# A two-layer graph network on one core: nodes numbered along a partition, statistics of the start two groups ahead, one power a step

## The chip, the cores and the metric

One NeuronCore of a Trainium2 chip runs the whole kernel. The metric is the time of one execution on the device in microseconds (us); three runs of the kernel before gave a median of 1169.79 us (1169.4 to 1181.62).

## The reference

Both layers work on the same `x` of 8192 nodes with 128 features and the same `adj`, an 8192 x 8192 matrix of 0 and 1 in int32 in which an entry is 1 with probability 0.000488 (four neighbours a node on average).

```python
h = jnp.maximum(_layernorm(x), 0.0)
x = x + L0(h, adj, W, a)
h = jnp.maximum(_layernorm(x), 0.0)
x = x + L1(h, adj, Wq, Wk)

def L0(x, adj, W, a):
    h = x @ W
    e = (h @ a[:D, 0])[:, None] + (h @ a[D:, 0])[None, :]
    e = jnp.where(e > 0, e, 0.01 * e)
    attention = softmax(jnp.where(adj > 0, e, -1e12), axis=1)
    return elu(attention @ h)

def L1(features, adj, Wq, Wk):
    Qn, Kn = cos_normalize(features @ Wq.T), cos_normalize(features @ Wk.T)
    att = softmax(jnp.where(adj > 0, Kn @ Qn.T, -9e15), axis=1)
    prop = att @ features
    has = (adj.sum(axis=1) > 0)[:, None]
    prop = has * prop + (1 - has) * features
    return 0.5 * prop + 0.5 * features
```

## The kernel before

The 8192 nodes are cut into T = 64 tiles of P = 128. Node 128t+p lies in partition p of tile t. The kernel uses that almost all of `adj` is zero: it reads the matrix once (268 MB), makes a list of the edges of each tile, and gathers only the rows of the neighbours.

**The start (layer 0 without the edges).** The tiles go through in 16 groups of 4 (`GROUP`). For each group VectorE (`front`) takes mean and variance (L1189, L1202), POOL raises variance + eps to the power -0.5 (`rsqrt_var`, L778), VectorE multiplies that with the negative mean (`nmr`, L1193), ScalarE forms the normalized row (`norm_relu`, L903), TensorE turns it (L1033), VectorE copies it out of PSUM (L1198), TensorE multiplies by W (L1041), ScalarE stages the result with its logit (`stage_h`, L911 and L914), and SyncE stores it to a table in DRAM, `rows0`, with 132 floats a row (`store_h`, L726). POOL also adds up the normalized rows (`add_h0`, L784), from which a matmul over all partitions makes the column mean that a node without neighbours needs (L1076). In between SyncE starts the first 7 loads of `adj`; from group 8 on ScalarE and TensorE also work on the first four of them.

**The pass over adj (steps 0 to 71).** A load (`load_half`, L721) is half of a tile's rows of `adj`, 128 rows of 4096 int32, 16 KB each, into a ring of three buffers. A step s of every engine is written out by hand in a fixed order, and works on several tiles at once, each with its lag. TensorE packs 16 entries into one word (`spread_bits`, L1057), ScalarE adds the entries (`add_half`, L940), VectorE searches the words (lags 1 to 3) and so makes `gather_at` and `edge_node`; POOL gathers the neighbours' rows for layer 0 with lag 4, five chunks of 128 (L819, `gather_edges`); VectorE, ScalarE and TensorE weigh and sum them (lags 5 and 6). With lag 7 the result becomes the new x and its variance is taken (`ve1`, L1326), POOL makes the power `rs1` (L848) between its second and third gather, VectorE makes `nm1` (L1366) in the middle of the step. With lag 8 ScalarE writes the second layer's normalized row to `row_out` (L961); TensorE turns it (L1096), VectorE copies it (`h2T`, L1339), TensorE multiplies (L1104), ScalarE squares (L980) and VectorE clamps the two norms (`n2s`, L1431), POOL makes their power (`invs`, L860) at the end of the step; ScalarE scales (L990), VectorE puts the norm beside the row (L1459), and SyncE stores the row to `rows1` (L740), one tile a step. A load waits for the half three before it to be used by TensorE and ScalarE.

From step 34 on the first FIRST_TILES = 24 tiles of `rows1` are complete, and POOL gathers from them for layer 1 in advance (`gather_left`, L813): 88 gathers in steps 34 to 63, 24 in and after the drain (steps 64 to 71). For this each tile's edges are in two parts, those to the first 3072 nodes (up to 256) and the others (up to 384). If a tile had more, or a search missed an entry, all engines would take a slow general path instead.

**The second layer.** Four lags again; POOL issues three gathers a tile (L813) and two more for the first 8 tiles, TensorE forms products (L1141, L1149), VectorE dots (L1511), ScalarE weighs (L1009), and SyncE stores the tile to the output. Its loops on SyncE, TensorE and ScalarE are hardware loops made by `steps`.

An engine executes in order; `after(engine, semaphore, value)` is a wait. `pairs` is a hardware loop over two steps.

## Time and profile before

| | |
|---|---|
| median of three runs | 1169.79 us |
| profiled execution | 1172.53 us |
| its span | 1170.8 us |
| mean granted TensorE clock | 0.814 |
| busy: TensorE / VectorE / ScalarE / POOL | 71% / 71% / 73% / 66% |
| moved by DMA | 325.82 MB, 278 GB/s over the span |

The profile is of one execution; its span runs from the first instruction to the last. An engine's share is its busy time in the span. "Idle before" an instruction is the time in which its engine had nothing to run, and the arrow names what ended it. The DMA share is the mean busy share of 16 DMA engines. The chain of waits is followed back from the last instruction to what released each one; "issue" in it is time for which the profile shows no cause.

### The profile page before, as it was taken

To read this page: it belongs to the slowest core of one execution; us is meant where nothing else is said; L and a number is where in the kernel's file an instruction comes from. 1 tells how busy PE (TensorE), PEld (TensorE's weight loads), DVE (VectorE), ACT (ScalarE), POOL (GpSimd) and SP (SyncE) were. 2 spreads that over 40 slices of the span, in tenths; PEclk is the share of its full clock that TensorE was granted. 3 is DMA by queue.
4 is the path that set the end of the run, shared out by engine and by line. 5 is a ranking of instruction groups with operands and counts; after the bars stand their busy time and mean duration, and the time that the engine had idled before them with its cause. 6 is when DMAs were issued, how large, how long until landed. Compare 5 with 4: busy or idle time off the path is not lost.

```text
span 1170.8 us, 19613 instructions
## 1 busy us (share of the span) xinstructions
PE 837.1 (71%) x4120; PEld 559.1 (48%) x4120; DVE 835.0 (71%) x5643; ACT 855.9 (73%) x1569; POOL 773.5 (66%) x821
## 2 busy tenths in 40 slices
PE   4655777887777877777777867877653667777766
PEld 3442444444444544444444434444523656666665
DVE  6847587777877787877767767687743468787786
ACT  3677788888888888888878878888322457766665
POOL 4542355555555556787777777887777777777774
PEclk9887688878787878888777787878555689999998
DMA  7886999999999999999999999998122233333232
GB/s 219 266 273 273 417 401 413 394 407 389 398 386 401 386 385 380 391 404 400 389 369 384 396 385 383 377 392 328 42 44 57 62 68 74 69 69 70 66 72 53
DMA packets 68722, 325.82 MB, mean 278 GB/s; under 512 B 15760, under 2 KB 40770, under 8 KB 52245
## 3 DMA queue, kind: packets, MB, share of 16 engines
q1 hardware_dynamic: 48148, 285.69, 62.1%
q0 software_dynamic: 20480, 39.16, 13.2%
q8 instruction: 25, 0.41, 0.1%
q14 instruction: 69, 0.56, 0.1%
HBM read 316.08 MB, written 12.85 MB: 281 GB/s over the span
## 4 chain that ended last, share of the span: by engine, by line
POOL 30%; DMA 27%; issue 18%; PE 13%; DVE 8%; ACT 3%; POOLq 0%; SPq 0%; DVEq 0%; ACTq 0%
POOL room L813 18%; DMA room<-in_adj 14%; POOL G L819 9%; DMA G<-rows,gather_at 9%; PE bank L1057 5%; DMA rows<-room 2%; ACT summed_half L940 2%; PE bank L1104 2%; DMA room<-rows,edge_node 2%; POOL rs L848 1%; POOL invs L860 1%; PE bank L1112 1%; PE bank L1149 1%; PE bank L1100 1%; DVE top L1222 1%
## 5 line engine op out<-in xcount | busy, mean ns | idle before, releaser
L940 ACT ACTIVATE summed_half<-room 128x4096 uint8<-128x4096 int32 x128 | 462.5, 3613 | 56.2 <-DMA room<-in_adj 51.2
L819 POOL DMA_INDIRECT G<-rows,gather_at x320 | 329.9, 1031 | 160.1 <-issue 120.1
L813 POOL DMA_INDIRECT room<-rows,edge_node x320 | 314.6, 983 | 97.2 <-issue 90.4
L1057 PE MATMUL bank<-room,planes 128*128 128x512 fp8e5 x1024 | 330.3, 477 | 6.8 <-DMA room<-in_adj 6.7
L1057 PEld LDWEIGHTS bank<-room,planes 128*128 128x128 fp8e5 x1024 | 117.6, 116 | 193.2 <-issue 121.8
L1141 PE MATMUL bank<-H,away 128*128 (+1 forms) x640 | 99.1, 309 | 82.8 <-DVE away L1267 82.8
L921 ACT ACTIVATE away<-edge_mid,neg_mid 128x256 f32<-128x256 f32 (+1 forms) x256 | 127.9, 547 | 16.2 <-DVE neg_mid L1382 8.3
L1141 PEld LDWEIGHTS bank<-H,away 128*128 128x128 f32 x640 | 86.6, 213 | 94.5 <-issue 73.1
L1112 PEld LDWEIGHTS bank<-G,collect 128*128 128x128 f32 x640 | 99.3, 232 | 62.8 <-DVE collect L1274 55.4
L1511 DVE CUSTOM_DVE_ANT_0 room<-bank,room 128x128 f32<-128x128 f32 x320 | 72.8, 287 | 77.0 <-DMA room<-rows,edge_node 68.2
L1112 PE MATMUL bank<-G,collect 128*128 128x130 f32 x640 | 103.6, 319 | 30.0 <-DVE collect L1274 29.8
L1100 PE MATMUL bank<-count,tri 128*128 128x2 f32 x128 | 31.4, 315 | 120.2 <-DVE count L1356 120.2
L1274 DVE TENSOR_SCALAR collect<-lane,edge_row,weight 128x128 f32<-128x128 f32 x320 | 95.2, 358 | 27.0 <-ACT weight L972 26.8
L1009 ACT ACTIVATE room<-room,weight 128x130 f32<-128x130 f32 (+1 forms) x320 | 101.1, 391 | 14.1 <-ACT weight L1005 13.4
L1149 PE MATMUL bank<-room,collect 128*128 128x130 f32 x640 | 97.0, 305 | 7.6 <-issue 2.8
L1149 PEld LDWEIGHTS bank<-room,collect 128*128 128x128 f32 x640 | 87.3, 214 | 15.5 <-issue 13.2
L1267 DVE TENSOR_SCALAR away<-away,reach 128x256 f32<-128x256 f32 (+1 forms) x256 | 89.7, 391 | 6.3 <-issue 3.9
L1104 PE MATMUL bank<-wqk,h2T 128*128 128x384 f32 x128 | 89.0, 791 | 2.8 <-DVE h2T L1339 2.8
L1100 PEld LDWEIGHTS bank<-count,tri 128*128 128x128 f32 x128 | 25.9, 253 | 132.0 <-DVE count L1356 125.5
L1120 PEld LDWEIGHTS bank<-row_info,away 128*128 128x128 f32 x640 | 83.5, 196 | 10.7 <-issue 0.6
L860 POOL TENSOR_TENSOR invs<-n2s,minus_half 128x2 f32<-128x2 f32 x64 | 51.0, 797 | 43.8 <-DVE n2s L1431 43.0
L1120 PE MATMUL bank<-row_info,away 128*128 128x21 f32 x640 | 77.9, 262 | 0.0
(156 smaller groups left out, 1381.3 us busy)
## 6 DMA issues: line engine op xcount, KB each, us to landing
room<-in_adj SPq DMA_DIRECT2D x128, 2048.0 KB, 12.5
G<-rows,gather_at POOLq DMA_INDIRECT x320
room<-rows,edge_node POOLq DMA_INDIRECT x320, 6.5
rows<-room SPq DMA_DIRECT2D x16, 264.0 KB, 6.9
rows<-row_out SPq DMA_DIRECT2D x64, 66.0 KB, 13.2
out_rows<-hp SPq DMA_DIRECT2D x64, 64.0 KB
w0x<-in_w SPq DMA_DIRECT2D x1, 64.0 KB, 1.9
room<-in_wq SPq DMA_DIRECT2D x1, 64.0 KB, 2.1
```

The costliest lines, as they stand in the source:

```text
L813: nc.gpsimd.indirect_dma_start(out=rows, out_offset=None, in_=table, in_offset=bass.IndirectOffsetOnAxis(ap=nodes, axis=0)).then_inc(lande ...
L819: nc.gpsimd.indirect_dma_start(out=G[:, par, c], out_offset=None, in_=rows0, in_offset=bass.IndirectOffsetOnAxis(ap=gather_at[:, par, c:c ...
L921: last = nc.scalar.activation(away[:, par, STARTS[h]:STARTS[h] + WIDTH[h]], edge_mid[:, 0:WIDTH[h]], ACT.Abs, bias=neg_mid[:, t, h:h + 1])
L940: nc.scalar.activation(summed_half[:], wide[:, i % RING], ACT.Copy, accum_out=entries[:, t, h:h + 1]).then_inc(halves_added, 1)
L1009: last = nc.scalar.activation(GW[:, par, c, 0:D + 2], edges_of(s - 2, (ph - 2) % DEEP, c)[:, 0:D + 2], ACT.Copy, scale=weight[:, par, c:c ...
L1057: last = nc.tensor.matmul(words[par], planes[:, h * BITS // 2 + k], low_byte[:, i % RING, k * WORDS:(k + 1) * WORDS], start=(h == 0 and k ...
L1104: nc.tensor.matmul(qku[par], h2T[:], wqk[:].rearrange("p a d -> p (a d)"), start=True, stop=True).then_inc(q_ready, 1)
L1112: last = nc.tensor.matmul(agg[odd], collect[:, odd, c], G[:, odd, c, 0:D + 2], start=(c == 0), stop=(c == CHUNKS - 1))
L1120: last = nc.tensor.matmul(by_edge[par][:, c], spread[:, par, c * P:(c + 1) * P], row_info[:, par], start=True, stop=True)
L1141: last = nc.tensor.matmul(u_edge[odd][c], spread[:, odd, c * P:(c + 1) * P], H[:, s - 1, :], start=True, stop=True)
L1149: last = nc.tensor.matmul(agg[odd], collect[:, odd, c], GW[:, odd, c, 0:D + 2], start=(c == 0), stop=(c == CHUNKS - 1))
L1274: last = nc.vector.tensor_scalar(collect[:, par, c], lane[:], edge_row[:, t, c:c + 1], weight[:, par, c:c + 1], ALU.is_equal, ALU.mult)
```

## The change

Nodes are numbered along a partition: in the first 24 tiles partition p, tile t holds node 24p+t, in the other 40 it holds node 3072+40p+(t-24) (`tiles`). x is loaded in 8 parts of 4 KB a partition instead of 4 parts in pieces of 512 bytes; the stores to `rows0` have pieces of four rows; the stores to `rows1` are made once for four tiles, so `row_out` has 8 places; `adj` and the output have the same pieces as before, at other distances. In the start each of four small tensors has 4 places (`TURNS`), VectorE's order is set so that the statistics run two groups ahead of `nmr`, all its steps are written out, ScalarE takes `norm_relu` before `stage_h`, POOL makes only the powers, and the sum of the normalized rows comes from the copy of the turned rows (`accum_out`) and a reduction of 16 columns. In the pass POOL makes one power a step of three columns, the variance of tile s-7 and the two norms of tile s-8, and `nm1` is made at the end of VectorE's step. The general path is adapted to the new numbering. The core of the diff:

```diff
@@ -11,6 +11,7 @@
 T = N // P
 ROW = 132
 GROUP = 4
+GROUPS = T // GROUP
 CB = 512
 NB = N // CB
...
@@ -38,9 +39,10 @@
 FIRST = SLOTS
 LANE = SLOTS + 4
 INFO = SLOTS + 5
-XLOADS = 4
+XLOADS = 8
 CONSTS = 7
-ROWS = 4
+TURNS = 4
+ROWS = 8
 LN_EPS = 1e-5
 COS_EPS = 1e-4
...
+        CHUNK = T // XLOADS
+
+        def tiles(rows, first, last):
+
+            low = first < FIRST_TILES
+            part = rows[0:FIRST_TILES * P, :] if low else rows[FIRST_TILES * P:N, :]
+            start = 0 if low else FIRST_TILES
+            return part.rearrange("(p t) c -> p t c", p=P)[:, first - start:last - start, :]
 
         def pairs(eng, first, last, step):
...
-                             xv[:, c * CHUNK:(c + 1) * CHUNK, :]).then_inc(x_loaded[c], 16)
+                             tiles(x, c * CHUNK, (c + 1) * CHUNK)).then_inc(x_loaded[c], 16)
 
             def load_half(i):
...
-                    sp.dma_start(wide[:, i % RING], adjv[t][:, h * HALF:(h + 1) * HALF]) \
+                    sp.dma_start(wide[:, i % RING], tiles(adj, t, t + 1)[:, 0, h * HALF:(h + 1) * HALF]) \
                         .then_inc(adj_loaded[i % RING], 16)
 
             def store_h(g, par):
                 after(sp, h_staged, g + 1)
-                sp.dma_start(table0v[:, bass.ds(g * GROUP, GROUP), :], stage[:, par]) \
+                sp.dma_start(tiles(table0, g * GROUP, (g + 1) * GROUP), stage[:, par]) \
                     .then_inc(stored0[par], 16)
 
             for g in range(GROUPS):
...
-                if due(s, 8):
+                if due(s, 8) and s % GROUP == GROUP - 1:
+                    q = (s - 8) // GROUP
                     after(sp, row_staged, s - 8 + 1)
-                    sp.dma_start(table1t[s - 8], row_out[:, s % ROWS]).then_inc(stored1[s % ROWS], 16)
+                    sp.dma_start(tiles(table1, q * GROUP, (q + 1) * GROUP),
+                                 row_out[:, q % 2 * GROUP:(q % 2 + 1) * GROUP]).then_inc(stored1[q % 2], 16)
...
                         after(sp, b_out, s - 4 + 1)
-                        sp.dma_start(outv[s - 4], hp[:, ph % 2]).then_inc(b_stored[ph % 2], 16)
-                steps(sp, LAGS_B, step_b, DEEP)
+                        sp.dma_start(tiles(out, s - 4, s - 3)[:, 0, :], hp[:, ph % 2]).then_inc(b_stored[ph % 2], 16)
+                for s in range(T + LAGS_B):
+                    step_b(s, s % DEEP)
                 for par in range(2):
...
-            pool.wait_ge(consts, 5)
+            nc.gpsimd.memset(spans[:], 1.0).then_inc(consts, 1)
+            pool.wait_ge(consts, 6)
             nc.gpsimd.affine_select(out=ident[:], in_=ident[:], compare_op=ALU.not_equal, fill=1.0,
                                     base=0, pattern=[[-1, P]], channel_multiplier=1).then_inc(consts, 1)
-            nc.gpsimd.memset(h0_sum[:], 0.0).then_inc(h0_added, 1)
             nc.gpsimd.memset(G[:], 0.0).then_inc(lanes_cleared, 1)
 
-            def rsqrt_var(g, par):
+            for g in range(GROUPS):
                 after(pool, var_ready, g + 1)
-                after(pool, h0_ready, g - 1)
-                nc.gpsimd.tensor_tensor(rstd[:, par], ve[:, par], minus_half[:], ALU.pow) \
+                after(pool, h0_ready, g - TURNS + 1)
+                nc.gpsimd.tensor_tensor(rstd[:, g % TURNS], ve[:, g % TURNS], minus_half[:], ALU.pow) \
                     .then_inc(rstd_ready, 1)
 
-            def add_h0(g, par):
-                after(pool, h0_ready, g + 1)
-                after(pool, h0_added, g + 1)
-                nc.gpsimd.tensor_tensor(h0_sum[:], h0_sum[:], h0[:, par].rearrange("p k d -> p (k d)"),
-                                        ALU.add).then_inc(h0_added, 1)
-
-            def both(g, par):
-                rsqrt_var(g, par)
-                add_h0(g - 2, par)
-            rsqrt_var(0, 0)
-            rsqrt_var(1, 1)
-            pairs(pool, 2, GROUPS, both)
-            add_h0(GROUPS - 2, 0)
-            add_h0(GROUPS - 1, 1)
 
...
-                if due(s, 7):
-                    after(pool, v_ready, s - 7 + 1)
-                    nc.gpsimd.tensor_tensor(rs1[:, odd:odd + 1], ve1[:], minus_half[:, 0:1], ALU.pow) \
-                        .then_inc(r_ready, 1)
                 if due(s, 4):
                     gather_edges(par, 2)
...
                     done = LEFT * EARLY * (s - first) // (T - first)
                     gather_left(done, LEFT * EARLY * (s - first + 1) // (T - first))
-                if due(s, 8):
+                if due(s, 7) or due(s, 8):
+                    after(pool, v_ready, min(s - 7 + 1, T) if isinstance(s, int) else s - 7 + 1)
                     after(pool, norms_kept, s - 8 + 1)
-                    nc.gpsimd.tensor_tensor(invs[:, par], n2s[:, par], minus_half[:, 0:2],
+                    nc.gpsimd.tensor_tensor(inverse[:, par], spans[:, par], minus_half[:, 0:3],
                                             ALU.pow).then_inc(inv_ready, 1)
             for s in range(10):
                 step(s, s % 2)
             pairs(pool, 10, first, step)
-            for r in range(ROWS):
-                pool.wait_ge(stored1[r], 16 * FIRST_TILES // ROWS)
+            for q in range(2):
...
                 after(act, h0_turned, g - 1)
-                after(act, h0_added, g)
                 for k in range(GROUP):
                     last = nc.scalar.activation(h0[:, par, k], X[:, g * GROUP + k, :], ACT.Relu,
-                                                bias=nmr[:, par, k:k + 1], scale=rstd[:, par, k:k + 1])
+                                                bias=nmr[:, g % TURNS, k:k + 1],
+                                                scale=rstd[:, g % TURNS, k:k + 1])
                 last.then_inc(h0_ready, 1)
 
             def stage_h(g, par):
...
             def both(g, par):
+                norm_relu(g, par)
                 stage_h(g - 2, par)
-                norm_relu(g, par)
             norm_relu(0, 0)
             norm_relu(1, 1)
-            act.wait_ge(consts, 6)
-            both(2, 0)
-            both(3, 1)
-            pairs(act, 4, FREE, both)
+            act.wait_ge(consts, 7)
+            for g in range(2, FREE):
+                both(g, g % 2)
 
             def add_half(t, par, h):
 
...
                     after(act, m_ready, s - 8 + 1)
-                    after(act, stored1[s % ROWS], (s - 8) // ROWS * 16)
+                    after(act, stored1[(s - 8) // GROUP % 2], (s - 8) // ROWS * 16)
                     nc.scalar.activation(row_out[:, s % ROWS, 0:D], X[:, s - 8, :], ACT.Relu,
-                                         bias=nm1[:, par:par + 1], scale=rs1[:, par:par + 1]) \
...
                 if due(s, 8):
-                    after(act, inv_ready, s - 8 + 1)
+                    after(act, inv_ready, s - 8 + 2)
                     nc.scalar.activation(H[:, s - 8, :], qku[par][:, 2 * D:3 * D], ACT.Copy,
-                                         scale=invs[:, par, 1:2]).then_inc(u_ready, 1)
+                                         scale=inverse[:, par, 2:3]).then_inc(u_ready, 1)
             for s in range(T + LAGS):
...
 
-            pe.wait_ge(h0_added, GROUPS + 1)
-            for k in range(GROUP):
-                last = nc.tensor.matmul(bank[0][:, 0:1], h0_sum[:, k * D:(k + 1) * D], ones[:, 0:1],
-                                        start=(k == 0), stop=(k == GROUP - 1))
-            last.then_inc(mean_done, 1)
             pe.wait_ge(mean_copied, 1)
             nc.tensor.matmul(bank[0][0:1, 0:D], h0_col[:], w0x[:, 0:D], start=True, stop=True) \
                 .then_inc(mean_done, 1)
...
             def front(g, par):
 
                 odd = 1 - par
-                if isinstance(g, int) and g * GROUP % CHUNK == 0 and g < GROUPS:
-                    dve.wait_ge(x_loaded[g * GROUP // CHUNK], 16)
-                new = not isinstance(g, int) or g < GROUPS
-                if new:
+                if g > 4:
+                    keep_sources(g - 5, odd)
+                if g < GROUPS:
+                    if g * GROUP % CHUNK == 0:
+                        dve.wait_ge(x_loaded[g * GROUP // CHUNK], 16)
                     for k in range(GROUP):
                         last = nc.vector.bn_stats(stats[:, par, k], X[:, g * GROUP + k, :])
-                    mark(last)
-                if not isinstance(g, int) or 0 < g <= GROUPS:
-                    after(dve, rstd_ready, g)
-                    nc.vector.scalar_tensor_tensor(nmr[:, odd], mv[:, odd, :, 0], -1.0, rstd[:, odd],
+                    stats_at = mark(last)
+                if 2 <= g < GROUPS + 2:
+                    turn = (g - 2) % TURNS
+                    after(dve, rstd_ready, g - 2 + 1)
+                    nc.vector.scalar_tensor_tensor(nmr[:, turn], mv[:, turn, :, 0], -1.0, rstd[:, turn],
                                                    ALU.mult, ALU.mult).then_inc(nmr_ready, 1)
-                if not isinstance(g, int) or 1 < g <= GROUPS + 1:
-                    after(dve, h0_turned, g - 1)
-                    after(dve, h_ready, g - 3)
-                    nc.vector.tensor_copy(h0T[:, par], bank[par][:]).then_inc(h0T_ready, 1)
-                if new:
-                    chain.settle()
+                if g < GROUPS:
+                    chain.need(stats_at)
                     for k in range(GROUP):
-                        last = nc.vector.bn_aggr(mv[:, par, k], stats[:, par, k])
-                    mark(last)
-                if not isinstance(g, int) or g > 2:
-                    keep_sources(g - 3, odd)
-                if new:
-                    chain.settle()
-                    nc.vector.tensor_scalar(ve[:, par], mv[:, par, :, 1], LN_EPS, None, ALU.add) \
+                        last = nc.vector.bn_aggr(mv[:, g % TURNS, k], stats[:, par, k])
+                    mean_at = mark(last)
+                if 3 <= g < GROUPS + 3:
+                    after(dve, h0_turned, g - 3 + 1)
+                    after(dve, h_ready, g - 5 + 1)
+                    nc.vector.tensor_scalar(h0T[:, odd], bank[odd][:], 1.0, 0.0, ALU.mult, ALU.add,
+                                            accum_out=h0_sums[:, g - 3:g - 2]).then_inc(h0T_ready, 1)
+                if g < GROUPS:
+                    chain.need(mean_at)
+                    nc.vector.tensor_scalar(ve[:, g % TURNS], mv[:, g % TURNS, :, 1], LN_EPS, None, ALU.add) \
                         .then_inc(var_ready, 1)
-            for g in range(4):
+            for g in range(GROUPS + 5):
                 front(g, g % 2)
-            for c in range(1, XLOADS):
-                dve.wait_ge(x_loaded[c], 16)
-            start = chain.count
-            with dve.Fori(0, (GROUPS - 4) // 2, 1) as i:
-                chain.repeated(i, start, 4)
-                front(i * 2 + 4, 0)
-                front(i * 2 + 5, 1)
-            assert chain.links == 4, chain.links
-            chain.count = start + (GROUPS - 4) // 2 * 4
+
             def search_max(par, g):
                 return nc.vector.max(top[:, g * HITS:(g + 1) * HITS], words[par][:, g * SEG:(g + 1) * SEG])
...
             dve.wait_ge(sources_kept, GROUPS)
             nc.vector.reduce_max(dmax_p[:], dst[:], AX.X).then_inc(dmax_own, 1)
-            dve.wait_ge(mean_done, 1)
-            nc.vector.tensor_scalar(h0_col[:], bank[0][:, 0:1], 1.0 / N, None, ALU.mult) \
+            link(nc.vector.reduce_sum(h0_sum[:], h0_sums[:], AX.X))
+            nc.vector.tensor_scalar(h0_col[:], h0_sum[:], 1.0 / N, None, ALU.mult) \
                 .then_inc(mean_copied, 1)
             dve.wait_ge(dmax_turned, 1)
             nc.vector.reduce_max(dmax_1[0:1, :], bank[1][0:1, 0:P], AX.X).then_inc(dmax_one, 1)
-            dve.wait_ge(mean_done, 2)
+            dve.wait_ge(mean_done, 1)
 
             link(nc.vector.memset(spare0[:, D:D + 1], 0.0))
...
                     first_at = mark(nc.vector.tensor_reduce(first[:], first_by[:], AX.X, ALU.add))
-                if lag(7):
-                    after(dve, r_ready, s - 7 + 1)
-                    nc.vector.scalar_tensor_tensor(nm1[:, odd:odd + 1], mv1[:, 0:1], -1.0,
-                                                   rs1[:, odd:odd + 1], ALU.mult, ALU.mult) \
-                        .then_inc(m_ready, 1)
                 if lag(1):
                     chain.need(top_at)
...
                                                    X[:, s - 8, :], ALU.mult, ALU.add)
-                    after(dve, inv_ready, s - 8 + 1)
-                    nc.vector.tensor_copy(row_out[:, s % ROWS, D:D + 1], invs[:, par, 0:1]) \
+                if lag(7):
+                    after(dve, inv_ready, s - 7 + 1)
+                    nc.vector.scalar_tensor_tensor(nm1[:, odd:odd + 1], mv1[:, 0:1], -1.0,
+                                                   inverse[:, par, 0:1], ALU.mult, ALU.mult) \
+                        .then_inc(m_ready, 1)
+                if lag(8):
+                    after(dve, inv_ready, s - 8 + 2)
+                    nc.vector.tensor_copy(row_out[:, s % ROWS, D:D + 1], inverse[:, par, 1:2]) \
                         .then_inc(row_staged, 1)
 
             self_at = {"cand": 0, "hsum": 0}
```

## Rows read from the trace of the kernel before

**Rows 1.** Stretches: us, busy us and instructions by engine, granted TensorE clock, DMA share, GB/s

```profile
4.00:17.00 13.00, 3.51 (x13) 2.76 (x14) 8.05 (x50) 3.29 (x8) 2.77 (x3) 1.00 0.97 271
94.00:99.90 5.90, 4.00 (x11) 1.72 (x12) 5.56 (x36) 3.42 (x5) 0.00 (x0) 0.50 0.00 0
99.90:806.30 706.40, 545.36 (x2431) 317.55 (x2430) 527.56 (x3876) 594.37 (x861) 462.90 (x490) 0.81 1.00 392
501.00:560.00 59.00, 43.74 (x206) 26.57 (x205) 45.41 (x330) 48.93 (x76) 47.03 (x51) 0.87 1.01 401
560.00:600.00 40.00, 30.92 (x137) 18.14 (x136) 27.04 (x198) 32.95 (x48) 29.11 (x32) 0.77 1.00 376
1000.00:1171.00 171.00, 119.75 (x840) 106.20 (x840) 128.84 (x758) 112.60 (x337) 122.59 (x123) 0.94 0.30 67
```

**Rows 2.** The page's DMA queues: packets, MB, share of 16 engines' span

```profile
q1 hardware_dynamic: 48148, 285.69, 62.1%
q0 software_dynamic: 20480, 39.16, 13.2%
```

**Rows 3.** POOL in order of time: start, us, line, tiles [idle before it, and why]

```profile
186.74 0.87 POOL L860 TENSOR_TENSOR invs<-n2s,minus_half 128x2 f32<-128x2 f32 x1 [1.53 <-DVE n2s L1431]
...
452.13 0.87 POOL L860 TENSOR_TENSOR invs<-n2s,minus_half 128x2 f32<-128x2 f32 x1 [1.55 <-DVE n2s L1431]
...
515.02 1.02 POOL L819 DMA_INDIRECT G<-rows,gather_at  x1 [0.30 <-issue]
516.07 0.57 POOL L848 TENSOR_TENSOR rs<-ve,minus_half 128x1 f32<-128x1 f32 x1
516.82 1.05 POOL L819 DMA_INDIRECT G<-rows,gather_at  x1 [0.17 <-issue]
...
806.32 0.74 POOL L860 TENSOR_TENSOR invs<-n2s,minus_half 128x2 f32<-128x2 f32 x1
```

**Rows 4.** The chain of waits from 620 to 800 us, by line

```profile
by line: POOL G L819 31.5%; issue 31.4%; POOL room L813 16.4%; DMA room<-in_adj 6.8%; POOL invs L860 4.1%; DMA G<-rows,gather_at 4.0%; POOL rs L848 2.9%; PE bank L1057 1.9%; PE bank L1104 0.8%; PE bank L1112 0.8%; POOLq L819 0.5%; PE bank L
```

**Rows 5.** Waits of POOL: total us, times, longest; then one in order of time

```profile
POOL rs L848 <- DVE ve L1326: 44.2, 36, 2.5
...
861.51 0.81 POOL L860 TENSOR_TENSOR invs<-n2s,minus_half 128x2 f32<-128x2 f32 x1 [2.30 <-DVE n2s L1431]
```

**Rows 6.** Waits of ScalarE in the start: total us, times, longest

```profile
ACT room L903 <- DVE nmr L1193: 18.0, 9, 10.7
...
ACT room L911 <- DMA rows<-room: 7.1, 4, 2.9
```

**Rows 7.** Lines of the first 90 us: busy, mean ns, idle before; then L1193 min/median/max

```profile
L1041 PE MATMUL bank<-w0x,room 128*128 128x130 f32 x128 | 24.7, 352 | 16.7 <-DVE room L1198 15.0 <-issue 1.6
...
L1189 DVE BATCH_NORM_STATS2 stats<-X 128x6 f32 (+1 forms) x64 | 13.9, 280 | 1.9 <-issue 1.9
L1033 PE MATMUL bank<-ident,room 128*128 128x128 f32 x64 | 13.9, 356 | 12.1 <-ACT room L903 12.1
...
L1193 DVE SCALAR_TENSOR_TENSOR nmr<-mv,rstd x16: 161/1152/1223, 12.6 to 75.8; 128x4 f32<-128x4 f32 x16
```

**Rows 8.** ScalarE in order of time, groups 8 to 15

```profile
44.03 1.64 ACT L903 ACTIVATE room<-X,nmr,rstd 128x128 f32<-128x128 f32 x4
...
47.59 1.65 ACT L903 ACTIVATE room<-X,nmr,rstd 128x128 f32<-128x128 f32 x4 [1.37 <-DVE nmr L1193]
...
53.27 1.64 ACT L903 ACTIVATE room<-X,nmr,rstd 128x128 f32<-128x128 f32 x4
...
85.29 0.50 ACT L911 ACTIVATE room<-bank 128x387 f32<-128x387 f32 x1 [2.94 <-DMA rows<-room]
```

**Rows 9.** Issue to landing, us: the stores of line L726, then those of L740

```profile
DMA to landing us min/median/max: 2.6/6.9/10.6
...
DMA to landing us min/median/max: 1.6/13.2/15.1
```

**Rows 10.** The chain of waits in the drain: start us, us, what

```profile
858.92 1.66 PE bank L1104 x2
```

More of the change, by code:

```diff
@@ L310, in build @@
         row_staged = sem("row_staged")
-        stored1 = [sem(f"stored1_{p}") for p in range(ROWS)]
+        stored1 = [sem(f"stored1_{p}") for p in range(ROWS // GROUP)]
         bad_ready = sem("bad_ready")
@@ L1063, in _ @@
             both(1, 1)
-            both(2, 0)
-            both(3, 1)
-            pairs(pe, 4, FREE, both)
+            for g in range(2, FREE):
+                both(g, g % 2)
             pe.wait_ge(planes_ready, 1)
```

62 lines of the change are left out of this document (33 added, 29 removed).

## The prediction

> **What bounds the kernel now.** I cut the span into stages first [rows 1]. From 99.9 to 806.3 us the DMA engines are busy 1.00 of the time at 392 GB/s: this is the adjacency pass, 60% of the span. Just ahead of it their share is zero; behind it, in the drain and the second layer, it is 0.30 or less, and something else is the bound there. The queues [rows 2] price the pass. The SyncE queue's packets took 62.1% of 1170.8 us, 727 us. Of its 48148 packets 16384 are adjacency rows (128 loads of 128 rows), some 31,800 are short pieces of 512 or 528 bytes. At 29 to 42 ns of one engine each, over 16 engines, those are 58 to 83 us (29: 512 bytes at the 271 GB/s and share of 0.97 of the x loads [rows 1]; 42: below), which leaves 5.0 to 5.2 us for one adjacency load; I use 5.1. The gathers' 13.2% is 154.5 us for 640, 0.24 us each. The pace confirms this [rows 3]: the power L860 comes once a step, at 186.74 (s=10), 452.13 (s=33) and 806.32 (s=62), so a step takes 11.54 us at first and 12.21 us later, when 88 gathers of L813 over 30 steps are added. Two loads, five gathers and a store make 10.2 + 1.2 + 0.3 = 11.7; 2.93 more gathers are 0.70, and the pace rose by 0.67. So the pass is paid in DMA time at both paces.
>
> POOL is close behind in the second half: gathers follow each other at 1.3 us, so eight of them and two powers fill 11.6 us of a step of 12.2. From 620 to 800 us the chain of waits runs mostly through POOL [rows 4], which comes back below as a rival. In the drain (steps 64 to 71, from 819 us) POOL issues gathers almost back to back while the DMA engines have little to do, so there it is the bound.
>
> In the start the chain passes through ScalarE and two kinds of stall [rows 6, 8]: it waits for `nmr` (18.0 us in 9 waits, 10.7 of them the first, before any data is there, so 7.3 in 8) and for the stores of layer 0's rows (7.1 us in 4).
>
> **The change part by part. The start.** From group 8 a pair of groups costs ScalarE two times `norm_relu`, two times `stage_h` and one adjacency half. From 44.03 to 53.27 that is 9.24 us, 1.37 of them a wait for `nmr` [rows 8]; without it 7.87. The four pairs up to 85.29 take 41.3 us, so 31.5 at best. Both waits lose their reason. Statistics two groups ahead make `nmr` ready early, and POOL no longer does L784, beside which the 0.16 us of L1193 became 1.15 at the median [rows 7]. A store in 2112-byte pieces holds the queue for less.
> The Trainium skill, "GPSIMD Engine Reference", section Specifications, says that GpSimd shares its SBUF interfaces with VectorE and contends with its two-input instructions. By that rule a power that runs beside L1193 would still stretch it, and one beside the copy L1198, with its one input, would not.
>
> The store of group 8 sits behind one adjacency load: 0.4 issue, 5.1, 0.8 of its own and 1.6 until landed, 8 us after the half before is used. The new order asks for it after 7.87 + 1.65, so this wait goes. Next late is TensorE. Per group L1041 took 24.7/16 = 1.54 and L1033 13.9/16 = 0.87 on the mean [rows 7]; with the copy between them and two handoffs (some 1.1) and 2.0 to 2.9 for the half's eight matmuls a pair is 9.5 us at this mean and, when TensorE is at its quicker pace, about 7.9. I put the four pairs at the middle, 8.7: 34.8, a gain of 6.5. A store's wait of some 2 us before group 8, and 1 us of pace there, add 3. Against it stand 1.1 us because the first `nmr` now comes behind one more group's statistics (four of L1189, 0.28 each), 0.3 for a reduction of 16 partial sums, with its wait, where a matmul result lay ready, and perhaps 0.4 for the accumulation in 16 copies. Sum **-8**; bounds -3 (the `nmr` waits go, and half of them return elsewhere) and -13 (31.5 for the pairs). Shorter x loads gain nothing: the first statistics wait for the 16 writes of `planes`, not for x. The stretch from the last staged group to 99.9 (VectorE's setup and two steps) stays.
>
> **The adjacency pass.** Loads keep their 16 KB pieces and gathers their 528 bytes. Only the store of `row_out` changes, from 128 pieces a step to 128 pieces of 2112 bytes every fourth step. The price of a piece: a 264 KB store lands in 2.6 us at least, a 66 KB one in 1.6 [rows 9], so 384 pieces more cost 1.0 us, or 0.33 us of all engines a step (42 ns of one engine); at 29 ns it is 0.23. In long pieces at the adjacency's 2.1 MB in 5.1 us it is 0.16. The gain of 0.07 to 0.17 us in 56 steps is 4 to 10; I take **-7**. POOL's freed time (below) lies beside DMA time here and counts nothing as long as the share is 1.00. If POOL is the true bound of the later part, its 0.34 us and its waits for `ve` (44.2 us in 36 over the kernel [rows 5]) count as well, up to 15 us more.
>
> The pitch of the adjacency rows changes: partition p reads row 24p+t (later 3072+40p+t-24) instead of 128t+p, 768 KB or 1.25 MB apart instead of 32 KB. No row shows such a pitch. The nearest rows are windows of equal mix with 401 and 376 GB/s [rows 1], 6% apart: that bounds the unknown at +43 us for the 706, and below at nothing, since the engines are already at a share of 1.00 with pieces that do not change. I take 0: what the trace shows as the limit is busy engines, and they move the same pieces.
> The Trainium skill, "DMA: Bandwidth & Descriptors", section Latency and other measured facts, speaks against the change: copies of 16 KB pieces fall from 214 to 207 GB/s at a row pitch of 512 KiB and to 164 at 2 MiB. The largest power of two in both new pitches is 256 KiB, below its first figure; an estimate from that page by its 512 KiB figure is 3% of 121 loads of 5.1 us, +20 us, and the sum would be about 0.
>
> **One power a step.** With the removed L848 the next gather starts at 516.82, 0.78 us after the end of the one before, instead of the usual 0.30 [rows 3]: 0.48 saved. The remaining power grows from two columns to three; with one column at 0.57 and two at 0.74, 0.88. Net 0.34 a step. It counts where POOL is the bound: steps 64 to 71, 2.7 us. What the power waits for grows: now for tile s-8's norms and tile s-7's variance both. Queued behind it on POOL are the L813 gathers of the drain and the next G gathers, for which VectorE's `z` waits; behind `nm1`, moved to the end of VectorE's step, is one copy and the next step, and ScalarE's `row_out` of that step waits for it. Before, ScalarE waited at the same place for the same power (L990), so what is new is one hop, some 0.25 us. The new loop is power 0.88, `nm1` 0.25, L1104 1.66 [rows 10] and, estimated at 0.2 to 0.5 us each with their handoffs, `row_out`, transpose, copy, two squares and clamp, some 2.8: 5.6 us. It hides under a step of 11.5 or 9.2; in step 69 POOL has only 4 gathers and the power (6 us), and in step 68 three (4.9), so it may cost 0.7 there. The wait of 2.30 us for the norms at 861.51 [rows 5] stays. Sum of the drain -4 at best, -1 at worst; I take **-3**, some waits for `ve` being gone too.
>
> **The second layer** stays: 208 gathers of L813 at some 1.28 us and their landings. The output's pieces are still 512 bytes, and SyncE's loop, now written out, is waited for by nobody. The last store of `row_out`, four times as large, lands in 2.6 us, within POOL's last three gathers of 3.8.
>
> **Sum.** -8 - 7 - 3 = -18. The profiled execution took 1172.53 us, 1.7 more than its span and 0.2% over the median 1169.79 of the three runs. 1172.5 - 18 = 1154.5, against the median **1152**.
>
> **The rivals.** *Only the ends gain (21%)*: short pieces cost the DMA engines less than their landings say, or the new pitch takes back what the stores give. With -8 and -3 from the ends and 0 to +10 from the pass, 1159 to 1169; I give 1163. For it: windows of the pass differ by more than the 7 us with nothing changed. *The new pitch slows the adjacency reads (12%)*: one per cent of 121 loads of 5.1 us is 6.2 us, so from 3% on it takes all that the rest gives. At the 43 us of the two windows the kernel is at 1152 + 43 = 1195, slower. For it: 706 us have no slack. Against it: the pieces stay 16 KB whole, and the loads run at the rate of busy engines. *POOL was the bound of the later pass (13%)*: that stretch of the chain is 31% L819, 16% L813 and only 7% adjacency loads [rows 4]. If so, steps go from 12.2 towards 11.7 and the kernel to 1137. Against it: a share of 1.00 through the same stretch, and a pace that rose by just the price of the gathers. *The longer loop sets the pace (4%)*: 0.25 us in 62 steps, +16, 1168. *The general path*, which would take many times as long, is excluded: counted from the inputs, the new tiles hold at most 219 and 366 edges in their two halves, where 256 and 384 fit.
>
> **How the numbers follow.** The forecast has 50% (1143 to 1159). The range takes in the freed POOL, and above it the first rival and a pitch that costs 4%: **1130 to 1177**, leaving out some 14 in 100. This kernel's measurement can tell about 1% from no change, 11.7 us. Faster by over 1% (under 1158): nearly all of the forecast and the freed POOL, 0.61. Slower (over 1181.5): most of the pitch case, 0.10. Within: 0.29.
>
> **What would show it.** Right: adjacency loads run without a pause from some 8 us before 99.9; no wait of ScalarE for `nmr` beyond the first, and few for stores; L1193 mostly near 0.16 us; steps of about 11.4 and later 12.1 us, with the gap of 0.7 kept; drain steps of 8.9 instead of 9.2. Wrong: steps of the pass longer at a share of 1.00 and fewer GB/s (pitch); later steps at the pace of the first ones (POOL was the bound); a start still stalled by TensorE.

## The result and the profile after

The changed kernel took **1164.04 us** (median of 6, 1162.46 to 1165.68), the kernel before in the same rounds 1169.6 us (6 runs). The ratio is 0.994, 95% interval 0.9911 to 0.9968: a gain of 7 us. The forecast was 1152, a gain of 18. The time lies inside the stated range, 1130 to 1177, and in the band "within 1% of no change", which had been given 0.29.

The page: the span, the busy times by engine, and the queues.

```profile
span 1162.0 us, 18898 instructions
...
PE 838.2 (72%) x4112; PEld 554.9 (48%) x4112; DVE 818.0 (70%) x5660; ACT 857.0 (74%) x1569; POOL 718.6 (62%) x742
...
q1 hardware_dynamic: 34132, 285.69, 61.7%
q0 software_dynamic: 20480, 39.16, 12.5%
```

SyncE's queue carries the same bytes in 14,016 packets fewer than in [rows 2], and its share of the span went from 62.1% to 61.7% (62.1% and 62.0% in the second profiles below). The windows (columns as in [rows 1]), the pass last:

```profile
4.00:17.00 13.00, 3.01 (x11) 2.25 (x11) 8.74 (x57) 3.19 (x8) 3.80 (x4) 1.00 0.85 323
...
89.00:94.70 5.70, 3.74 (x11) 1.62 (x12) 5.39 (x35) 3.21 (x5) 0.00 (x0) 0.54 0.00 0
...
94.70:801.10 706.40, 546.80 (x2419) 313.20 (x2418) 524.67 (x3871) 595.84 (x861) 433.82 (x435) 0.81 0.99 393
```

The pass begins 5.2 us earlier (94.7, not 99.9), behind the same gap without a transfer, and takes 706.4 us up to the power of s = 62, as before to the tenth. POOL's power at s = 10, 33, 62 and 71, with gathers of one step between, against [rows 3]:

```profile
180.59 0.92 POOL L860 TENSOR_TENSOR inverse<-spans,minus_half 128x3 f32<-128x3 f32 x1 [3.69 <-DVE spans L1410]
...
448.12 0.92 POOL L860 TENSOR_TENSOR inverse<-spans,minus_half 128x3 f32<-128x3 f32 x1 [4.06 <-DVE spans L1410]
...
510.32 1.06 POOL L822 DMA_INDIRECT G<-rows,gather_at  x1 [0.57 <-issue]
511.69 1.01 POOL L822 DMA_INDIRECT G<-rows,gather_at  x1 [0.30 <-issue]
513.00 1.00 POOL L822 DMA_INDIRECT G<-rows,gather_at  x1 [0.30 <-issue]
...
801.11 0.92 POOL L860 TENSOR_TENSOR inverse<-spans,minus_half 128x3 f32<-128x3 f32 x1 [0.98 <-DVE spans L1410]
...
873.95 0.88 POOL L860 TENSOR_TENSOR inverse<-spans,minus_half 128x3 f32<-128x3 f32 x1
```

A step of the first part takes 267.5/23 = 11.63 us (11.54 before), of the later part 353.0/29 = 12.17 (12.21 before). The gathers now follow each other unbroken. The chain of waits from 620 to 800 us, beside [rows 4]:

```profile
by line: DMA room<-in_adj 44.8%; PE bank L1056 12.5%; issue 12.5%; ACT summed_half L939 5.4%; PE bank L1097 5.1%; DMA G<-rows,gather_at 4.2%; PE bank L1093 2.0%; POOL G L822 1.9%; DVE top L1208 1.6%; DVE X L1274 1.0%; DVE cand_b L1292 0.9%;
```

POOL's gathers held 48% of this stretch and the adjacency loads 7%; now it is 2% and 45%. The 48% is of one profile, though. In the second profile of the kernel before (below) the same stretch reads:

```profile
by line: DMA room<-in_adj 38.7%; issue 16.1%; POOL G L819 11.6%; DMA G<-rows,gather_at 7.6%; PE bank L1057 7.3%; POOL room L813 4.2%; ACT summed_half L940 3.4%; PE bank L1112 2.4%; PE bank L1104 2.2%; POOL invs L860 2.0%; DVE collect L1274 
```

There it is 16% and 39%. So POOL and the loads were both near the path before, and POOL has left it; what took its place is all but as long.

The waits of the start (total us, times, longest), beside [rows 6], and the line that makes `nmr`, beside [rows 7]:

```profile
ACT room L902 <- DVE nmr L1188: 26.6, 12, 11.6
DVE source L1161 <- ACT room L914: 25.3, 10, 6.1
...
ACT room L911 <- DMA rows<-room: 2.9, 2, 2.7
```
```profile
L1188 DVE SCALAR_TENSOR_TENSOR nmr<-mv,rstd x16: 143/146/158, 13.5 to 71.5; 128x4 f32<-128x4 f32 x16
```

The instruction got its 0.15 us, and yet ScalarE waits for `nmr` longer than before: 15.0 us in 11 waits behind the first one, where it was 7.3 in 8. VectorE and then ScalarE in order of time show why:

```profile
44.13 0.16 DVE L1161 COPY source<-bank 128x3 f32<-128x3 f32 x1 [1.84 <-ACT room L914]
...
44.34 0.86 DVE L1183 BATCH_NORM_STATS2 stats<-X 128x6 f32<-128x128 f32 x4
45.12 0.15 DVE L1188 SCALAR_TENSOR_TENSOR nmr<-mv,rstd 128x4 f32<-128x4 f32 x1
```
```profile
43.82 0.27 ACT L914 ACTIVATE room<-bank 128x129 f32<-128x129 f32 x1
45.30 1.65 ACT L902 ACTIVATE room<-X,nmr,rstd 128x128 f32<-128x128 f32 x4 [1.21 <-DVE nmr L1188]
```

`front` begins with `keep_sources` (L1161), which waits for `stage_h` (L914) of five groups back. Only behind it come the statistics and `nmr`. ScalarE's new order puts `norm_relu` ahead of `stage_h`, so from the end of L914 to the next `norm_relu` there is a round trip over VectorE: 1.21 us of waiting in each pair of groups, and a pair takes 9.07 us (54.37 and 63.44 have the same row). Without the wait it would be 7.86.

To know what one profile is worth, both kernels were profiled a second time.

> The kernel before, unchanged, for a second profile. Theory A (the changed start gains little): the seventh load is issued at 94 to 98 us here too, so its 99.9 us in the first profile were a late one, and the start's real gain is 0 to 3 us. Theory B (the start gained 5 us, which is lost later): the seventh load is issued at 99 to 100 us again. By both, steps 33 to 62 take 354 to 359 us.

Before: 1169.5 us, span 1167.8; first load of the pass issued at 99.99, s = 33 at 449.84, s = 62 at 804.35.

> The changed kernel, unchanged, for a second profile. Both theories: the seventh load at 93 to 95 us, steps 33 to 62 in 352 to 354 us. Should the latter come out at 356 us or more, the difference of 1 to 6 us between one power and two powers is within what one profile can tell, and only the ratios speak.

After: 1161.66 us, span 1159.9; the same three at 96.21 (93 to 95 had been expected), 447.89 and 799.99. The mean of two profiles each, by stage:

| us | before | after | difference |
|---|---|---|---|
| first load of the pass issued | 99.96 | 95.47 | -4.5 |
| from there to s = 33 | 351.0 | 352.5 | +1.5 |
| s = 33 to 62 | 354.4 | 352.5 | -1.8 |
| s = 62 to 71 | 75.1 | 73.0 | -2.1 |
| the rest | 288.9 | 287.4 | -1.5 |

The sum is -8.4, against -7.0 by the ratio. Stages of one kernel repeat within some 2.4 us, so the -4.5 is seen between these two programs, and each of the other rows only just. But the old start by itself isn't fixed: in three experiments below that leave it as it was, the pass begins at 94.9 to 97.4 us. In one of them (`adj` at the new distances, 95.9) ScalarE's last wait for a store of layer 0's rows is 0.69 us where [rows 8] has 2.94. The changed start has 93.5 to 96.2 in five profiles. So how much of the -4.5 the change made isn't shown.

### The profile page after: what moved, and what is told of

The parts are those of the page before. It is cut to its first block, busy times and chain, and to the rows that moved or that the text cites. A ratio compares the mean times of both kernels' runs of the same rounds, so it can differ in the third digit from the quotient of the medians.

```text
span 1162.0 us, 18898 instructions
## 1 busy us (share of the span) xinstructions
PE 838.2 (72%) x4112; PEld 554.9 (48%) x4112; DVE 818.0 (70%) x5660; ACT 857.0 (74%) x1569; POOL 718.6 (62%) x742
## 3 DMA queue, kind: packets, MB, share of 16 engines
q1 hardware_dynamic: 34132, 285.69, 61.7%
## 4 chain that ended last, share of the span: by engine, by line
DMA 36%; PE 19%; POOL 14%; issue 12%; DVE 11%; ACT 7%; POOLq 0%; SPq 0%; DVEq 0%; ACTq 0%
DMA room<-in_adj 31%; POOL room L816 12%; PE bank L1056 8%; ACT summed_half L939 5%; DMA room<-rows,edge_node 3%; PE bank L1097 3%; PE bank L1134 2%; PE bank L1142 2%; POOL G L822 1%; PE bank L1040 1%; DMA G<-rows,gather_at 1%; DVE room L1496 1%; PE bank L1093 1%; DVE top L1208 1%; ACT room L902 1%
## 5 line engine op out<-in xcount | busy, mean ns | idle before, releaser
L822 POOL DMA_INDIRECT G<-rows,gather_at x320 | 325.1, 1016 | 186.7 <-issue 128.8
L1105 PEld LDWEIGHTS bank<-G,collect 128*128 128x128 f32 x640 | 95.7, 226 | 61.4 <-DVE collect L1258 57.3
L860 POOL TENSOR_TENSOR inverse<-spans,minus_half 128x3 f32<-128x3 f32 x65 | 59.4, 915 | 101.7 <-DVE spans L1410 101.3
L1274 DVE SCALAR_TENSOR_TENSOR X<-hmin,hsum 128x128 f32<-128x128 f32 x64 | 19.0, 297 | 122.8 <-ACT hmin L986 122.8
```

Source lines behind the costliest of these rows:

```text
L822: nc.gpsimd.indirect_dma_start(out=G[:, par, c], out_offset=None, in_=rows0, in_offset=bass.IndirectOffsetOnAxis(ap=gather_at[:, par, c:c ...
L1105: last = nc.tensor.matmul(agg[odd], collect[:, odd, c], G[:, odd, c, 0:D + 2], start=(c == 0), stop=(c == CHUNKS - 1))
```

## The experiments

**The numbering.** The kernel before, its adjacency rows at the new distances; and the changed kernel with the old ones.

```diff
-sp.dma_start(wide[:, i % RING], adjv[t][:, h * HALF:(h + 1) * HALF])
+sp.dma_start(wide[:, i % RING], tiles(adj, t, t + 1)[:, 0, h * HALF:(h + 1) * HALF])
```

> The kernel before, in which only the loads of adj read the rows of the new numbering (768 KB or 1.25 MB apart); everything else keeps the old one, so the output mixes rows of other nodes. The pass from step 10 to 62 took 619.6 us before and 620.5 after the change. Theory C (the pitch costs about the 7 us that the long stores give, so both cancel): the pass is 626 to 628 us and the kernel about 7 us slower than before, ratio 1.006. Theory B (bytes bind the DMA engines in the pass, neither pitch nor pieces matter): 619 to 621 us, ratio 1.000.

> The changed kernel, in which only the loads of adj read the rows of the old numbering (32 KB apart), so the output mixes rows of other nodes. Theory C (the new pitch costs 7 us): steps 10 to 62 take 613 us, the kernel is 7 us faster than the changed one, ratio 0.989 to before. Theory B (pitch costs nothing): 620 us, ratio 0.994 to 0.995 as the changed kernel.

Measured: 1.0017 (0.9981 to 1.0053) for the first; 0.9929 (0.9897 to 0.9962) for the second, where the changed kernel has 0.994. Distances of 768 KB and 1.25 MB cost nothing that can be told, in either direction; the first interval leaves them 6 us at most, where the two windows of the prediction had allowed 43. That rival is out.

**The pieces of `row_out`.** Long pieces alone in the kernel before; and its short store issued twice, the second to a table that nobody reads.

```diff
-if due(s, 8):
-    sp.dma_start(table1t[s - 8], row_out[:, s % ROWS])
+if due(s, 8) and s % GROUP == GROUP - 1:
+    sp.dma_start(tiles(table1, q * GROUP, (q + 1) * GROUP),
+                 row_out[:, q % 2 * GROUP:(q % 2 + 1) * GROUP])
```
```diff
 sp.dma_start(table1t[s - 8], row_out[:, s % ROWS])
+sp.dma_start(rows2t[s - 8], row_out[:, s % ROWS])
```

> The kernel before with row_out of eight tiles, stored once for four tiles in pieces of 2112 bytes; the rows land at the places of the new numbering while the gathers look for the old one, so layer 1 mixes rows of other nodes. Theory C (pieces cost time, cancelled by the pitch): steps 10 to 62 take 612 to 614 us instead of 619.6, the kernel is 7 us faster, ratio 0.994. Theory B (bytes bind): 619 to 621 us, ratio 1.000.

> The kernel before, in which every row_out is stored a second time, in 528-byte pieces, to a table that nobody reads: 56 stores more in the pass. If a piece costs the 42 ns of one engine that the landings said, a step grows by 0.33 us: steps 10 to 62 take 637 us, the kernel about 1188 (ratio 1.016). By bytes alone (66 KB at 392 GB/s, 0.17 us a step) the pass takes 629 us and the kernel 1179 (ratio 1.008). If a store slips into idle time of the engines: 620 us and ratio 1.000.

Measured: long pieces 1.0021 (0.9983 to 1.0059), nothing. The store twice 1.005 (1.0018 to 1.0081), +6 us. The queue's row of the two, the page:

```profile
q1 hardware_dynamic: 41236, 285.69, 61.9%
```
```profile
q1 hardware_dynamic: 57364, 290.02, 63.1%
```

From s = 10 to 62 the kernel with the doubled store took 628.6 us, against 619.6 in [rows 3], 617.9 in the second profile of that kernel and 624.3 in the kernel with long pieces: 4 to 11 us for 52 stores, 0.08 to 0.21 each. 66 KB at the 392 GB/s of the pass are 67,584/392,000 = 0.17 us. So a 528-byte piece is paid by about its bytes. My 42 ns a piece would have asked for 0.34 us a store, 17.5 in all, and a ratio of 1.016, outside the interval.

**The power.** One power a step alone, in the kernel before; the changed kernel with an idle power of one column, first between its gathers, where L848 was, then at the step's end.

```diff
+if due(s, 7):
+    after(pool, v_ready, s - 7 + 1)
+    nc.gpsimd.tensor_tensor(idle_power[:, odd:odd + 1], spans[:, par, 0:1], minus_half[:, 0:1], ALU.pow)
```
```diff
 nc.gpsimd.tensor_tensor(inverse[:, par], spans[:, par], minus_half[:, 0:3], ALU.pow).then_inc(inv_ready, 1)
+nc.gpsimd.tensor_tensor(idle_power[:, odd:odd + 1], spans[:, par, 0:1], minus_half[:, 0:1], ALU.pow)
```

> The kernel before with the one power a step of three columns and nm1 at the end of VectorE's step, nothing else of the change. By the trace of the changed kernel the drain and what follows gain 2.4 us and the pass nothing: steps 10 to 62 in 620 us, step 62 to 71 in 73 instead of 75.3, ratio 0.998. If the longer loop cost time in the pass and something else of the change paid for it, the pass is over 625 us and the ratio above 1.002.

> The changed kernel with a power of one column that nobody reads put back between POOL's second and third gather, with its wait for the variance. If POOL never bounds the pass, steps 10 to 62 stay at 620 us and only the drain loses 2 to 3 us: ratio 0.996 to 0.997. If POOL was the bound of the later steps, steps 33 to 62 go from 353 us to 363 or more, ratio above 1.003.

> The changed kernel with the same idle power of one column, but right behind the remaining one at the end of POOL's step, so that the gathers are not broken off and nothing waits for more than before (nothing of the computation is left out). Theory A (what counts is POOL's time in all): as with the idle power between the gathers, 9 to 11 us more than the changed kernel, a ratio to the kernel before of 1.001 to 1.004. Theory B (what counts is the place: the break between the gathers, and the wait for the variance there): 0 to 4 us more, 0.994 to 0.997.

| | ratio to before | s = 33 to 62 | 62 to 71 |
|---|---|---|---|
| one power, nothing else | 0.9935 (0.9914 to 0.9955) | 352.1 | 74.0 |
| changed, idle power between | 1.0025 (0.9989 to 1.0061) | 359.2 | 74.4 |
| changed, idle power last | 0.9984 (0.9961 to 1.0007) | 352.1 | 75.1 |

The one power has the whole measured gain, where 0.998 was expected, and the idle power between the gathers takes it away; its 1.0025 and 359.2 us lie between the two accounts given for it. Taken out or put in, the second power is worth 7 to 10 us. In the later pass of one profile each it is 2 us taken out of the kernel before and 7 put into the changed one. (The profiled execution of "one power, nothing else" took 1167.07 us, the slowest of its seven, so its stages show less than its ratio.) At the end of the step the same instruction costs the later pass nothing, but the ratio, 0.9984, lies between the two accounts again: 5 us below the kernel with the idle power between, 5 above the changed one. Windows from 450 to 800 us, changed kernel, idle power between, idle power last:

```profile
450.00:800.00 350.00, 270.50 (x1174) 153.03 (x1172) 257.15 (x1896) 291.84 (x435) 256.32 (x258) 0.80 1.00 390
```
```profile
450.00:800.00 350.00, 264.95 (x1165) 151.84 (x1164) 257.64 (x1881) 287.15 (x427) 270.48 (x283) 0.80 1.00 384
```
```profile
450.00:800.00 350.00, 270.43 (x1187) 155.37 (x1186) 258.86 (x1908) 292.20 (x436) 272.26 (x287) 0.80 1.00 391
```

POOL is 270 to 272 us busy in both with an idle power, 384 GB/s are moved in the one and 391 in the other, at a share of 1.00 in each. So in this stretch it isn't POOL's busy time that cost the 7 us, it is the place. Two things go with the place: the run of gathers is broken, and there is a wait for VectorE's variance. POOL in order of time, the idle power between and then last:

```profile
510.72 1.00 POOL L823 DMA_INDIRECT G<-rows,gather_at  x1 [0.30 <-issue]
511.83 0.57 POOL L852 TENSOR_TENSOR idle_power<-spans,minus_half 128x1 f32<-128x1 f32 x1
512.59 1.05 POOL L823 DMA_INDIRECT G<-rows,gather_at  x1 [0.19 <-issue]
...
524.83 0.56 POOL L852 TENSOR_TENSOR idle_power<-spans,minus_half 128x1 f32<-128x1 f32 x1 [1.11 <-DVE spans L1315]
```
```profile
508.02 0.90 POOL L861 TENSOR_TENSOR inverse<-spans,minus_half 128x3 f32<-128x3 f32 x1
508.89 0.60 POOL L863 TENSOR_TENSOR idle_power<-spans,minus_half 128x1 f32<-128x1 f32 x1
509.67 1.08 POOL L823 DMA_INDIRECT G<-rows,gather_at  x1 [0.18 <-issue]
```

Where nothing is waited for, both places cost POOL the same: between the gathers 0.87 us from one to the next instead of 0.30, so 0.57, and 0.60 at the end. What is left is the wait, as in the second row of L852. No run moved the wait without the power, so this is read from the traces and not tested. POOL's waits from 450 to 800 us, the idle power between and then the changed kernel:

```profile
POOL idle_power L852 <- DVE spans L1315: 9.8, 12, 1.8
```
```profile
POOL G L822 <- PE bank L1105: 13.9, 11, 1.8
POOL inverse L860 <- DVE spans L1410: 10.7, 17, 1.6
```

The changed kernel's POOL idles more than the other and the kernel is yet faster: its waits stand ahead of the run of gathers and behind it, and don't break it. What the 5 us between 0.994 and 0.9984 are is open: 2 lie in the drain, and the rest shows behind step 71, where both kernels run the same instructions (291.9 us, against 285.6 to 291.0 in all other profiles). That POOL's time counts for some of them isn't excluded.

**The order of the start.** The changed kernel with `keep_sources` moved behind `nmr`.

```diff
-                if g > 4:
-                    keep_sources(g - 5, odd)
                 if g < GROUPS:
...
+                if g > 4:
+                    keep_sources(g - 5, odd)
```

> The changed kernel, in which VectorE keeps the sources of group g-5 after it made nmr of group g-2, not before. Theory: in the changed start the wait for nmr did not go, it got another cause. VectorE waits for ScalarE's stage_h of group g-5, which since the new order comes behind norm_relu of group g-3, and only then takes the statistics and nmr; ScalarE then waits 1.2 to 1.6 us for that nmr (26.6 us in 12 waits). With the move these waits fall under 15 us in all (the first alone is 11.6), the last group is staged some 4 us earlier than at 81.1 us, and the kernel is 3 to 5 us faster than the changed one, ratio 0.990 to before. Rival: TensorE's round of L1040, L1032 and the copy holds the start at 3.7 us a group anyway; then the waits change place and the ratio stays 0.994.

Measured: 0.9935 (0.9914 to 0.9956), not 0.990. ScalarE's `norm_relu` at 44.53 and 52.27 has no wait before it, and this pair of groups took 7.74 us instead of 9.07: the round trip is real, and TensorE does not hold a pair at the longer time. Other pairs wait for a store (2.77 us at the most). The waits for `nmr` fell only to 22.4 in 8, where under 15 was expected, and the pass began at 92.51, 2 to 4 us before the changed kernel's, yet s = 62 came at 798.9 (801.1 and 800.0 there). What the order is worth in the whole kernel, 0.6 us by the ratios, is below what these rounds can tell.

**The gap ahead of the pass.** That kernel, with VectorE's first two searches (steps 0 and 1) put ahead of its last two `front` and its setup, so that the ring's buffers come free earlier. With it go two edits not shown here: TensorE packs the first half of tile 2 right behind its last projection, and ScalarE waits for `edge_mid` only where it uses it. Which of the three did how much wasn't tried.

```diff
-            for g in range(GROUPS + 5):
+            for g in range(GROUPS + 3):
                 front(g, g % 2)
...
+            for s in range(2):
+                step(s, s % 2)
+            for g in range(GROUPS + 3, GROUPS + 5):
+                front(g, g % 2)
```

> The kernel of after_keep_late, in which VectorE searches the first tile before it keeps the last two groups' sources and does its setup, TensorE packs the first half of tile 2 right behind the last projection, and ScalarE waits for edge_mid only where it uses it. In the changed kernel the DMA engines are idle for some 10 us before the load at 94.72, because that load waits for that half. If bytes bind the pass, its start decides: this load goes out at 82 to 86 us, and the kernel is 7 to 10 us faster than after_keep_late, ratio 0.982 to 0.986. If VectorE's later steps set the start of the pass, the gain is under 3 us.

> The kernel with the early first search, and an idle power of one column between the second and third gather of every step (its result is not used; nothing of the computation is left out). Theory A (POOL's time per step counts in the pass whatever the start does): a ratio to the kernel before of 0.9866 + 0.009 = 0.996, steps 33 to 62 in 356 to 359 us. Theory B (a power costs only as much as the start has gained, since the transfers set the pace): the power costs 3 us at most, 0.989, steps 33 to 62 in 353 to 355 us.

Measured: **1155.25 us**, 0.9866 (0.9829 to 0.9904), faster than both kernels; with the idle power 0.9949 (0.9912 to 0.9986). SyncE in order of time in the faster one, and the window from 84 to 94.7 us of the changed kernel and of this one:

```profile
84.55 16.64 SPq L735 DMA_DIRECT2D room<-in_adj  x4
```
```profile
84.00:94.70 10.70, 4.21 (x13) 2.01 (x14) 9.81 (x65) 6.35 (x5) 0.00 (x0) 0.52 0.21 79
```
```profile
84.00:94.70 10.70, 7.10 (x24) 4.49 (x25) 8.69 (x61) 7.21 (x7) 0.00 (x0) 0.50 0.74 238
```

The pass starts 10 us earlier, s = 62 comes at 793.9 (6 to 7 us earlier) and the ratio moves by 0.0074, 8.7 us. The idle power costs 0.0083 here and 0.0085 in the changed kernel, 358.7 us in the later pass: as far as these ratios can tell, start and power add up.

## Why the prediction was wrong

- **The pass, -7 by longer pieces: the first step that failed.** It priced a piece at 42 ns from the difference of two landing times [rows 9], and the pass does not pay that difference. Long pieces, 6912 packets fewer, gave nothing (1.0021), and the doubled store cost 0.08 to 0.21 us, about its bytes. With this term at nothing the sum would have been -11.
- **The start, -8: mis-sized.** -4.5 us in the profiles at its end, inside my bounds of -3 and -13. L1188 did fall to 0.15 us. The waits for the stores fell less surely: from 7.1 us in both profiles before to 2.9 and 5.5. "No wait for `nmr` beyond the first" was wrong: I followed `nmr` to its statistics, and not to what stands ahead of it in VectorE's order, `keep_sources`, which waits for ScalarE. A pair of groups took 9.07 us where the sum had 8.7. In the total no gain of the start is shown: one power alone has 0.9935 and all changes together 0.994, and the idle power's kernel is at 1.0025 with the new start in it. The power of s = 62 tells where it went. In the five profiles with a break and no doubled store (the kernel before twice, with new distances, with long pieces, the idle power between) it comes at 804.2 to 806.3 us, whether the pass began at 93.5 or at 100.0. In the six without a break it comes at 798.9 to 801.5, whether the pass began at 92.5 or at 99.8. Only the two kernels with the early search, which begin at 84.6 and 85.1, keep a lead there.
- **One power, -3 in the drain: right there** (-2.1), **short elsewhere: the second step that failed.** I held that POOL's freed time counts nothing while the DMA share is 1.00. The share from 450 to 800 us was 0.99 to 1.01 in all kernels, at 384 to 392 GB/s, and yet one power alone gave 0.0065, 7.6 us. The freed time was a term put at nothing. The later part of the pass gained: 352.1 to 353.8 us in the seven profiles without a break (the changed kernel twice, with old distances, with `keep_sources` late, with the idle power last, the early search, one power alone), 354.2 to 359.2 in the seven with one. The rival that POOL was the bound had the right stretch, and the chain of waits [rows 4] pointed there. Its price, up to 15 us, was too high, since the loads were only 2 to 7 us behind. Its reason, POOL's time, is not what the later pass shows; in the total it is not excluded.
- **The rivals.** The new distances cost nothing. The longer loop of the power is seen in no stage. The time is that of "only the ends gain" (1163), by luck: the start shows no gain in the total, and the middle gained in its later part.
- **The second layer** stayed within 1.5 us.

In the kernel before, VectorE's `nmr` took 0.16 us with no L784 beside it and 1.15 to 1.22 us with one, and then it ended with it; in the changed kernel it took 0.14 us inside the bar of a power. The two kernels in order of time:

```profile
14.42 0.16 DVE L1193 SCALAR_TENSOR_TENSOR nmr<-mv,rstd 128x4 f32<-128x4 f32 x1 [0.35 <-POOL rstd L778]
...
18.20 1.27 POOL L784 TENSOR_TENSOR room<-room 128x512 f32<-128x512 f32 x1
18.27 1.22 DVE L1193 SCALAR_TENSOR_TENSOR nmr<-mv,rstd 128x4 f32<-128x4 f32 x1 [0.56 <-POOL rstd L778]
```
```profile
17.49 1.01 POOL L795 TENSOR_TENSOR rstd<-ve,minus_half 128x4 f32<-128x4 f32 x1 [2.17 <-DVE ve L1202]
18.10 0.14 DVE L1188 SCALAR_TENSOR_TENSOR nmr<-mv,rstd 128x4 f32<-128x4 f32 x1
```

The Trainium skill, "GPSIMD Engine Reference", section Specifications, has GpSimd contend with VectorE's instructions that have two SBUF inputs. For L784 the trace agrees, 18.27 + 1.22 = 19.49 beside 18.20 + 1.27 = 19.47; that a power would stretch `nmr` too, as the prediction read it, the trace does not bear out. The Trainium skill, "DMA: Bandwidth & Descriptors", section Latency and other measured facts, has copies in 16 KiB pieces slow down at row pitches of large powers of two, 512 KiB the smallest of them. By my estimate from it 20 us would have been lost; both tests of the distances show none, so for pitches of 768 KB and 1.25 MB the measurement decides against that estimate. No run here has a pitch that is such a power of two.

What stays open: why the first part of the pass (s = 10 to 33) took 265.6 to 267.5 us in the changed kernel and 263.4 to 265.4 before. It is not the distances (266.9 with the old ones) and not `keep_sources` (266.8); the early search has 264.7. The kernel with long pieces alone, which has the old start, has 266.1, so it may go with a pass that begins early and not with the new order; neither was tried by itself.

## What to carry to other kernels

Price a small transfer beside large ones by its bytes at the rate of the busy engines, and test it by doubling it; the difference of landing times was no price here. When a wait is removed, read the engine's whole order up to the instruction waited for: the first wait ahead of it is the new bound. And a DMA share of 1.00 does not say that nothing else counts: where the chain of waits names another engine, in more than one profile, look at which wait breaks its run, and try to move the wait before shortening the work.

## What the runs showed of the hardware

- A share of 1.00 stands beside 384 and beside 391 GB/s, in windows of 350 us in which one kernel got further than the other. The share alone can't tell a pass that transfers set from one that they nearly set.
- A copy that also sums (L1198 with `accum_out`) is followed by a read of its accumulator, 83 ns long in the trace. It delays nothing that the trace can show: the copy starts at 41.50, the read and the instruction behind it both at 42.12, and without `accum_out` the instruction behind the same copy starts 0.61 us after it, too (15.75 and 16.36). I had put down 0.4 us for all 16.
- The start of an unchanged program part isn't fixed. In the three kernels that differ from the one before only in the adjacency's distances or in the stores of the pass, the pass began at 94.9 to 97.4 us, and at 99.8 to 100.0 in the three profiles of the kernel before and of the one with one power. A change of start under 5 us is read only between profiles of the same two programs, and better from the ratio.
